# Scales of the dequantization loaded as two halves of 1024 columns

### What does this kernel compute?

```python
vals = NVFP4_LUT[idx]
vals = vals.reshape(N, K // block, block) * scales[:, :, None]
...
x = _layernorm(x + attention(x))             # x: [8, 2048, 2048] float32
gate = x @ Wg.T                              # Wg, Wu: [16384, 2048], Wd: [2048, 16384]
up = x @ Wu.T
inter = gelu(gate) * up
x = _layernorm(x + inter @ Wd.T)
```

### Which lines change?

Each scale load becomes two of 1024 columns with semaphores of their own. The first half of batch n+2 is issued once the first half of batch n is dequantized, and now stands ahead of the spill of batch n in SyncE's order; the second half stays behind it. VectorE waits for each half by itself.

```diff
-    "pk0", "pk1", "sc0", "sc1", ...
+    "pk0", "pk1", "sc00", "sc01", "sc10", "sc11", ...
...
-                        if half == 0:
-                            dve.wait_ge(S["sc%d" % s], 16 * (n // 2 + 1))
+                        dve.wait_ge(S["sc%d%d" % (s, half)], 16 * (n // 2 + 1))
...
-            def load_scale(n):
+            def load_scale_half(n, half):
                 name = order[n]
                 src = sc_g[name[2]][name[1]] if name[0] == "g" else sc_d[4 * name[1] + name[2]]
                 if n >= 2:
-                    sp.wait_ge(S["deq"], 4 * n - 4)
-                sp.dma_start(out=SC[n % 2], in_=src[None, :, :].broadcast_to([16, 8, 2048]),
-                             ).then_inc(S["sc%d" % (n % 2)], 16)
+                    sp.wait_ge(S["deq"], 4 * n - 6 + 2 * half)
+                sp.dma_start(out=SC[n % 2][:, half * 1024:(half + 1) * 1024],
+                             in_=src[None, :, half * 1024:(half + 1) * 1024].broadcast_to([16, 8, 1024]),
+                             ).then_inc(S["sc%d%d" % (n % 2, half)], 16)
+
+            def load_scale(n):
+                load_scale_half(n, 0)
+                load_scale_half(n, 1)
...
                 for _ in stretch[key]:
+                    if 6 <= n_spill + 2 < len(order):
+                        load_scale_half(n_spill + 2, 0)
                     if n_spill >= 3:
                         spill(n_spill)
                     if 6 <= n_spill + 2 < len(order):
-                        load_scale(n_spill + 2)
+                        load_scale_half(n_spill + 2, 1)
                     n_spill += 1
```

### Where does the old version spend its time?

The page is one execution under the profiler, slowest core; times in us unless marked ns, Lnnn a source line. Parts: engine busy times, 40 slices in busy tenths (PEclk is TensorE's granted clock), DMA queues, the critical chain, the costliest instruction groups (busy, mean ns, idle before and its releaser), DMA issues.

```text
span 6851.3 us, 90157 instructions; the slowest of 8 cores (6819.9 to 6851.3 us)
## 1 busy us (share of the span) xinstructions
PE 6652.8 (97%) x32896; PEld 3094.8 (45%) x32896; DVE 3530.5 (52%) x6562; ACT 1183.0 (17%) x2565; POOL 203.9 (3%) x269
## 2 busy tenths in 40 slices
PE   7999998899999999999999999999999999999999
PEld 3444444444444444444444444444444444444444
DVE  5666667567777777777777773211222222222213
ACT  6565666220000000000000002000000000000001
POOL 0000000220000000000000000000000000000000
PEclk9999999999999999999999999999999999999999
DMA  5111114487777777777777775112222221121122
GB/s 142 23 36 24 36 24 81 124 219 190 172 168 166 169 175 166 169 166 167 175 171 176 171 171 215 74 74 80 80 74 74 74 74 74 74 74 74 74 80 92
DMA packets 187630, 795.52 MB, mean 116 GB/s; under 512 B 64960, under 2 KB 73280, under 8 KB 104000
## 3 DMA queue, kind: packets, MB, share of 16 engines
q1 hardware_dynamic: 151344, 689.00, 32.3%
q0 software_dynamic: 35856, 100.74, 13.1%
HBM read 726.84 MB, written 239.08 MB: 141 GB/s over the span
## 4 chain that ended last, share of the span: by engine, by line
PE 86%; DMA 6%; DVE 4%; issue 3%; ACT 1%; SPq 0%; DVEq 0%; POOL 0%; ACTq 0%; POOLq 0%
PE pp L452 44%; PE pp L475 26%; PE pp L297 6%; PE pp L382 3%; PE pp L291 3%; DMA mem<-usc 2%; DMA mem<-dsc 2%; PE pp L366 2%; PE pp L335 2%; PE pp L351 1%; DVE mem L831 1%; DMA mem<-gsc 1%; DVE cst L668 1%; DMA mem<-x 1%; ACT mem L554 0%
## 5 line engine op out<-in xcount | busy, mean ns | idle before, releaser
L452 PE MATMUL pp<-mem 128*128 128x512 bf16 x16384 | 3552.4, 380 | 16.0 <-DVE mem L855 15.8
L452 PEld LDWEIGHTS pp<-mem 128*128 128x128 bf16 x16384 | 1604.6, 98 | 1958.3 <-issue 33.7
L475 PE MATMUL pp<-mem 128*128 128x512 bf16 x8192 | 1778.3, 380 | 18.9 <-DVE mem L855 18.9
L855 DVE TENSOR_TENSOR mem<-mem,pp 128x512 bf16<-128x512 bf16 x512 | 350.1, 686 | 1772.9 <-PE pp L452 1765.6
L475 PEld LDWEIGHTS pp<-mem 128*128 128x128 bf16 x8192 | 801.9, 98 | 992.3 <-issue 31.8
L609 ACT ACTIVATE mem<-pp 128x512 bf16<-128x512 f32 x512 | 305.6, 597 | 4915.9 <-PE pp L452 4691.1
L879 DVE TENSOR_TENSOR mem<-pp,mem 128x512 f32<-128x512 f32 x1024 | 703.3, 690 | 789.5 <-PE pp L475 780.8
L831 DVE SCALAR_TENSOR_TENSOR mem<-mem 128x1024 bf16<-128x1024 fp8e4 x768 | 922.4, 1225 | 169.6 <-DMA mem<-usc 78.1
L297 PE MATMUL pp<-mem 128*128 128x512 bf16 x2048 | 566.4, 379 | 0.0
L668 DVE TENSOR_REDUCE cst<-pp 128x1 f32<-128x512 f32 (+3 forms) x640 | 387.1, 609 | 253.5 <-PE pp L335 175.6
L544 ACT ACTIVATE mem<-pp,cst 128x512 bf16<-128x512 f32 (+3 forms) x640 | 397.3, 623 | 355.9 <-DVE cst L668 351.0
(11 more groups left out here) (59 smaller groups left out, 1960.1 us busy)
## 6 DMA issues: line engine op xcount, KB each, us to landing
wspg<-mem SPq DMA_DIRECT2D x128, 1024.0 KB, 9.2
mem<-wspg SPq DMA_DIRECT2D x128, 1024.0 KB, 4.8
mem<-gsc SPq DMA_DIRECT2D x64, 1024.0 KB, 13.0
mem<-usc SPq DMA_DIRECT2D x64, 1024.0 KB, 12.6
mem<-dsc SPq DMA_DIRECT2D x64, 1024.0 KB, 10.8
wspd<-mem SPq DMA_DIRECT2D x64, 1024.0 KB, 8.6
mem<-wspd SPq DMA_DIRECT2D x64, 1024.0 KB, 8.8
mem<-x SPq DMA_DIRECT2D x32, 1024.0 KB, 7.5
```

Source lines behind the costliest of these rows:

```text
L452: mm = pe.matmul(out=pp[2 * m + ts][:], lhsT=WG[b % 2][m][:, kt, n2 * 128:(n2 + 1) * 128], rhs=H1T[:, kt, ts * 512:(ts + 1) * 512], start= ...
L475: mm = pe.matmul(out=pp[4 + hb][:], lhsT=INTER[:, kt, tt * 128:(tt + 1) * 128], rhs=WD[:, kt, hb * 512:(hb + 1) * 512], start=(kt == 0), s ...
```

### How fast was the old version?

| what | us |
|---|---|
| time, median of 3 runs | 7147.89 |
| lowest and highest of the 3 | 6863.51, 8121.25 |
| the profiled execution's own time | 6852.86 |
| span of its slowest core | 6851.3 |
| TensorE matmul busy in that span | 6652.8 (97%) |
| VectorE busy | 3530.5 (52%) |

### What was predicted before the run?

The prediction took TensorE to set the pace, delayed by waits on VectorE's queue. From 6852.86 us it subtracted 18 us of waits won and added 3 us of cost, giving about 6838 us, range 6808 to 6872.

### What happened to the run time?

Change in run time: -0.61%.

The ratio of the times after to before is 0.9939, 95% interval 0.9917 to 0.996: 0.6% faster. The lowest of seven executions went from 6849.51 to 6819.73 us, and the profiled ones from 6852.86 to 6822.6 us; each of these pairs alone is 0.4% apart, inside the interval.

A forecast was written before the change was run, and what follows sets the result against it.

The forecast's parts named there:

- the round trip: Dequantizing stage: a scale load leaves only once its whole batch is used, then needs 12.9 to 14.2 us.
- the cost side: SyncE's queue: 192 more load issues and the first half ahead of the previous batch's spill, charged 3 us together.
- Nearly all 140.6 us should go: VectorE's scaled multiply: its idle time for scales, 140.6 us, should almost vanish with half loads; most of it slack.
- about 18 us of the 47.6 as won: TensorE's waits for VectorE's queue, 47.6 us: about 18 us won, where a multiply came late behind scales.
- the charge: SyncE's queue: 3 us added for more load issues and the first half ahead of the spill, neither on TensorE's path.
- the ceiling: TensorE's waits ahead of gate and up, down, and in the output projection: 47.6 us, the most the change can return.
- Other such waits come from the order alone, and these stay: VectorE's queue: TensorE's other waits come from pieces put ahead of a multiply and remain; no separate size given.
- the rival: Feed-forward: smaller pieces crowd with spills and packed loads, 34.7 us of waits grow by half, 6870 us; no separate chance.
- the 2%: Whole execution: no change of 137 us either way; faster 0.02, within 0.95, slower 0.03.

### Why was the prediction right in direction and too small in size?

Forecast was 6838 us, 15 us off 6852.86; measured were 6819.7 to 6822.6 us, 30 us or more off it, a ratio of 0.9939 (0.9917 to 0.996).

**The main cause of the gain.** Late scales stopped VectorE, and a late VectorE multiply stopped TensorE; the change makes the scales less late. They were late in large part because each 1 MB load queued behind the 1 MB spill issued 0.4 us ahead of it. The number that shows it: with nothing changed but the order of the two statements, the whole load ahead of the spill, the mean span of a die fell from 6852.4 to 6810.4 us, at least as far as the change brings it on another chip (6848.5 to 6814.9 us), and VectorE's waits for scales on one core went from 117.5 to 29.2 us. The change itself puts only its first half ahead of the spill, and its gain comes from three parts that don't add up: cut in two with nothing issued earlier or ahead, the mean span was already 28.9 us under before, for VectorE starts on the half that has landed; cut and with the first half ahead of the spill, but both halves issued only when the whole batch is used, it was 12.7 us under; with the early start as well, which is the change, 33.6.

**The mechanism: the right wait, one of its reasons missed.** The prediction read that VectorE's 140.6 us of waits for scales were a matter of the round trip from the end of a batch to the landing, and that half loads would shorten it by leaving early. Waits did fall, to 63.6 us on the slowest core of the profile, and the early start is worth some 21 us (33.6 less 12.7). But it is one of three things that help, and the place in the queue was missed: the prediction named the new order only as something on the cost side.

**"Nearly all 140.6 us should go".** No: the second half is still behind the spill, lands 11.5 us after its issue and keeps 36.0 of 41.4 us of waits on one core of a second measurement. Put ahead as well, it lands in 7.8 us and keeps 1.2.

**The failed step: "about 18 us of the 47.6 as won", less 3.** The 47.6 us were TensorE's waits for the multiply, 34.7 us, and a wait in the output projection, 12.9. The sum gave 15 us, and the slowest core gained 30.2. Of the 15.2 us between them 2.7 are waits, about 6.6 the clock and 3 the charge; 2.9 are not accounted for.
- The size of the waits won was nearly right, and in part by luck: those for the multiply fell by 20.7 us, from 34.7 to 14.0. But the 18 us were reached from nearly all scale waits going and a part of TensorE's waits staying for the order alone. The scale waits fell by only 77.0 of 140.6 us, and no wait stayed for the order alone: the first error makes the forecast too large and the second too small. The 12.9 us in the output projection, counted into the ceiling, went to 14.9.
- The clock was left out, a term put at nothing without a reason. Four times a stall of 2.2 to 2.7 us was followed by a stretch at the 1.2 GHz level, in all about 6.6 us in the steady part of the stage before and none after. That the stall is the reason is read from the order of the rows; two stalls as long were not followed by it, and no run tried it apart. In the 2200 us of that part TensorE did 134 more matmuls after, 28.9 us of work, for 19.7 us less waiting. The 47.6 us were no ceiling either: with the scale loads left out after the sixth batch, the mean span of a die fell by 56.4 us.
- The 3 us for more issues and the new order have no counterpart in TensorE's waits. The issues cost SyncE 0.5 us each, and it waits for batches anyway; the new order by itself, with whole loads, was worth 42.0 us.

**"Other such waits come from the order alone, and these stay".** They don't: with the scale loads left out after the sixth batch, TensorE waited for the multiply 0 us on all four cores of the die at full clock. The waits need late scales or the traffic of their loads, and without them the time fell to 6801.3 us.

**The range and the rival.** The range of 6808 to 6872 us held the times, yet it was laid around too small a gain. The rival, smaller pieces that crowd with spills and packed loads and make VectorE late more often, did not come as a loss, but the crowding is there. Spills land in 10.8 us and not 9.2, and no engine waits on them. Packed codes land later as well (the gate's in 10.8 us and not 8.3 on one core), and VectorE, which never waited for them before, waits 7 to 23 us per core. That is less than the 77.0 us it no longer waits for scales on the slowest core. The gain is under the 2% that the prediction did not expect it to reach.

**What stays open.** With the first half ahead of the spill but both halves issued only when the whole batch is used, the mean span was 16 us over that of the mere cut, both halves behind the spill (6839.7 against 6823.5 us), though VectorE waited about as long for scales in both (98 and 94 us, mean of eight cores in the profiled executions). TensorE's waits ahead of down were the longer ones there, 6.0 to 34.4 us per core after 2.0 to 11.2, so the place of a wait matters beside its length; what puts it there was not tried apart. Nor was the traffic of the scale loads parted from the wait for them. How much of the cut's 28.9 us comes from the smaller size and how much from the semaphore of each half was not tried either.

### What carries over to other kernels?

When a load that gates the next step and a store that nobody waits for are released by the same event, issue the load first: here that alone, two statements exchanged, was worth at least as much as halves, new semaphores and an earlier start with half the load left behind the store (42.0 us of mean span against 33.6). Price a wait of TensorE with the slower clock that follows it, read from narrow windows behind each wait, and compare the work done in equal time, not only the idle sums. And before calling a wait a matter of program order, take the suspected cause out once: it gives the ceiling.

### What did the runs show of the hardware?

- A load's place in the queue counted for more than its size. On one core, loads of 1024 KB landed in 12.0 us in the median behind a spill of 1 MB and in 9.5 ahead of it; loads of 512 KB in 10.5 behind it and in 7.6 ahead.
- The edit touches SyncE's queue only, and yet the packed codes on GpSimd's queue landed later: the gate's in 10.8 us in the median after 8.3, on core 1.
- Four stalls of 2.23 to 2.68 us were followed by a granted clock of 0.66 to 0.69 over 5 us. Two others as long in the same stretch, 2.34 us at 1951 and 2.43 us at 2291, were not: the clock behind them stayed at 1.00.
- The eight cores, with one program and each its own batch element, differ by 31.4 us before (6819.9 to 6851.3) and 15.0 after. In the profile before, core 3 waited 16.8 us for the multiply and core 6 34.7 us, so over half of the spread was in these waits.
